# Experts' first product in column tiles of 64, and PE's chunk loop written out

### What does this kernel compute?

```python
x = x + _L0_conv_ref(_ln_c(x), L0_conv_w)
t = _to_tokens(x)
# _L0_ffn_ref(_ln_t(t), ...), with xf of 8192 x 64:
probs = softmax(xf @ gate_w + gate_b)
top2_vals, top2_idx = top_k(probs, 2)
cw = zeros((N, 8)).at[arange(N)[:, None], top2_idx].add(top2_vals)
for w1, b1, w2, b2, we in experts:      # w1 64 x 128, w2 128 x 64
    h = gelu(xf @ w1 + b1)
    acc = acc + we[:, None] * (h @ w2 + b2)
t = t + acc
```

### What was edited?

The first product's four matmuls of 128 columns become eight of 64 columns: for each half of the weights and each half of the tokens, the lower 64 hidden units go to PSUM partitions 0 to 63 and the upper 64 to partitions 64 to 127 of the same bank. PE's loop over the chunks 1 to 6 becomes a Python loop, so its instructions are written out with constant addresses and wait values. The other engines keep their loops.

```diff
@@ -1075,8 +1075,12 @@
                     pe.wait_ge(gelu_done, n - 1)
                 for w_half in (w_hi, w_lo):
                     for r in range(2):
-                        last = pe.matmul(bank(H + 2 * (u % 2) + r), w_half[:, u * HIDDEN:(u + 1) * HIDDEN],
-                                         xT[:, ds(c * CTOK + r * W, W)], start=(w_half is w_hi), stop=(w_half is w_lo))
+                        at = (H + 2 * (u % 2) + r) * W
+                        for q in range(2):
+                            last = pe.matmul(ps[q * CH:(q + 1) * CH, at:at + W],
+                                             w_half[:, u * HIDDEN + q * CH:u * HIDDEN + (q + 1) * CH],
+                                             xT[:, ds(c * CTOK + r * W, W)], start=(w_half is w_hi),
+                                             stop=(w_half is w_lo))
                 last.then_inc(g1_done, 1)
 
             def second_product(c, u):
@@ -1128,7 +1132,7 @@
             logits(3)
             transpose_gates(0)
             ffn(0, first=True)
-            with pe.Fori(1, NCH - 1) as c:
+            for c in range(1, NCH - 1):
                 ffn(c)
             ffn(NCH - 1, gates=False)
             for u in range(UNITS - G2_LAG, UNITS):
```

### What did one profiled run look like?

How to read it: one execution, slowest core, us unless ns; L and a number is a source line. 1 busy time by engine, 2 the same in 40 slices (tenths; PEclk the granted TensorE clock), 3 DMA queues, 4 the chain that set the end, 5 groups by cost and what they waited for, 6 DMA issues and landing times.

```text
span 215.8 us, 3603 instructions
## 1 busy us (share of the span) xinstructions
PE 183.6 (85%) x958; PEld 71.8 (33%) x958; DVE 146.8 (68%) x459; ACT 116.6 (54%) x153; POOL 124.9 (58%) x117
## 2 busy tenths in 40 slices
PE   2966297877756397989999999999999999999990
PEld 2954134434556243422222222222222222222220
DVE  0899999999977996387484584684683683344352
ACT  2439713170078474449665665665666656656640
POOL 7697225767253251346766576566567557666763
PEclk9999859699978769999999999999999999999997
DMA  6940000000000038658479479299298198397101
GB/s 187 308 70 3 0 2 2 2 0 0 3 0 0 0 102 169 134 122 181 96 162 205 96 171 205 60 199 211 72 206 181 65 206 172 87 198 162 52 0 49
DMA packets 16316, 22.33 MB, mean 103 GB/s; under 512 B 2344, under 2 KB 8112, under 8 KB 16304
## 3 DMA queue, kind: packets, MB, share of 16 engines
q1 hardware_dynamic: 16144, 22.04, 45.4%
q10 hardware_dynamic: 160, 0.15, 0.2%
HBM read 19.82 MB, written 2.36 MB: 103 GB/s over the span
## 4 chain that ended last, share of the span: by engine, by line
PE 51%; DVE 27%; DMA 9%; issue 6%; ACT 3%; SPq 1%; DVEq 1%; POOLq 1%; POOL 1%; ACTq 0%
PE ps L1093 26%; PE ps L1078 24%; DMA gbc<-gate_rows 6%; DVE ssum L615 3%; DVE xn L702 3%; DVE xn L721 3%; DVE xn L627 3%; DMA cw<-in_conv_w 2%; DVE w_lo L675 2%; DVE y_sb L854 1%; DVE gbc L698 1%; ACT hl L490 1%; DVE topi L815 1%; DVE work L727 1%; ACT work L419 1%
## 5 line engine op out<-in xcount | busy, mean ns | idle before, releaser
L400 POOL TENSOR_TENSOR x<-x,y_sb 128x512 f32 (+1 forms) x63 | 80.1, 1271 | 52.2 <-DVE y_sb L854 51.4
L543 ACT ACTIVATE work<-ps,bias_sb,w_back 128x1024 f32<-128x1024 f32 x64 | 76.9, 1204 | 49.7 <-PE ps L1078 49.6
L854 DVE SCALAR_TENSOR_TENSOR y_sb<-ps,bias_sb,gbc 128x512 f32<-128x512 f32 x64 | 47.9, 750 | 53.2 <-PE ps L1093 42.9
L1093 PE MATMUL ps<-work,w_sb 128*64 128x512 f32 x256 | 68.8, 617 | 1.2 <-DVE y_sb L854 1.1
L1078 PE MATMUL ps<-xT,w_hi 128*128 (+1 forms) x128 | 39.6, 392 | 0.0
L1078 PE MATMUL ps<-xT,w_lo 128*128 (+1 forms) x128 | 39.0, 387 | 0.0
L993 PE MATMUL ps<-qpad,cw_bd 128*128 128x512 bf16 x72 | 21.6, 457 | 6.3 <-POOL qpad L355 6.3
L1093 PEld LDWEIGHTS ps<-work,w_sb 128*64 128x64 f32 x256 | 12.8, 135 | 29.0 <-issue 24.2
L1078 PEld LDWEIGHTS ps<-xT,w_hi 128*128 128x128 f16 x128 | 8.3, 100 | 41.7 <-issue 40.6
L355 POOL TENSOR_TENSOR qpad<-work,xn 128x512 bf16<-128x512 f32 (+1 forms) x8 | 10.5, 1310 | 15.9 <-DVE work L727 15.9
L379 POOL TENSOR_TENSOR hl<-xn,hl x8 | 9.2, 1155 | 15.9 <-DVE hl L777 9.0
(11 more groups left out here) (112 smaller groups left out, 182.7 us busy)
## 6 DMA issues: line engine op xcount, KB each, us to landing
gbc<-gate_rows SPq DMA_DIRECT2D x16, 768.0 KB, 10.6
gbc<-gate_rows SPq DMA_DIRECT2D x16, 256.0 KB, 3.9
x_sb<-in_x SPq DMA_DIRECT2D x8, 256.0 KB, 5.0
out<-x SPq DMA_DIRECT2D x8, 256.0 KB, 10.9
w_raw<-in_W SPq DMA_DIRECT2D x2, 256.0 KB, 5.8
w_sb<-in_W SPq DMA_DIRECT2D x1, 256.0 KB
gate_rows<-gateT SPq DMA_DIRECT2D x8, 32.0 KB, 2.0
cw<-in_conv_w ACTq DMA_DIRECT2D x2, 72.0 KB, 4.0
```

The costliest lines, as they stand in the source:

```text
L400: pool.tensor_tensor(x2[:, ds(c * W, W)], x2[:, ds(c * W, W)], y_sb[:, u % H_RING, :], ALU.add).then_inc(added, 1)
L543: act.activation(h_sb[:, u % H_RING, :], bank(H + 2 * (u % 2), 2 * W), ACT.Gelu, bias=b1_sb[:, u:u + 1], scale=w_back[:, u:u + 1]).then_in ...
L854: dve.scalar_tensor_tensor(y_sb[:, u % H_RING, :], bank(Y + u % 2), b2_sb[:, u:u + 1], gbc[:, slot, u, :], ALU.add, ALU.mult).then_inc(wei ...
L1093: last = pe.matmul(ps[r * CH:(r + 1) * CH, (Y + u % 2) * W:(Y + u % 2 + 1) * W], w2_sb[:, u, :], h_sb[:, u % H_RING, r * W:(r + 1) * W], s ...
```

### How fast was the old version?

| | before |
|---|---|
| time, median of 3 runs | 216.85 us (216.72 to 216.9) |
| the profiled execution's own time | 217.73 us |
| its span in the profile | 215.8 us |
| PE busy in the span | 183.6 us, 85% |
| PE weight loads (PEld) | 71.8 us, 33% |
| DVE busy | 146.8 us, 68% |
| ACT busy | 116.6 us, 54% |
| POOL busy | 124.9 us, 58% |
| chain that ended last: second product, first product | 26%, 24% of the span |
| granted TensorE clock, mean | 0.945 |

### Faster or slower?

Run time went down by 4.4%.

| | before | after |
|---|---|---|
| time, median | 216.83 us (216.72 to 216.9, 4 executions) | 207.03 us (206.52 to 208.74, 4 executions) |
| the profiled execution's own time | 217.73 us | 207.22 us |
| its span | 215.8 us | 205.4 us |
| PE busy | 183.6 us, 85% | 170.1 us, 83% |
| PE weight loads | 71.8 us, 33% | 86.0 us, 42% |

The ratio is 0.9563, 95% interval 0.9507 to 0.9618: the kernel is 9.8 us faster.

What follows compares the result with a forecast made beforehand. The prediction took PE to bound the expert stage. Saving 0.20 us of 1.98 us per expert of one chunk, over some 56 experts, was counted as 11 us off 216.83 us, giving 206.0 us, range 201 to 216.

Steps and rivals of the forecast that it cites:

- PE bounds the expert stage: From about 100 to 208 us PE binds at 1.98 us per expert of one chunk; ACT, POOL and DVE follow.
- a passage between tile shapes: Between PE's two products, changing tiling 128x128 to 128x64 and back drains the array; 0.27 us per expert, at most 15 us.
- The halves of 64 columns run side by side: In the first product, the eight f16 matmuls run two by two, in the same 0.86 us as the second product's.
- the way to a slower kernel that was named: First product's halves don't overlap: 1.7 us, kernel about 258 us; half overlap about 235; chance of slower 0.16.
- Writing out PE's loop over the chunks gives nothing: On PE, the unlooped instructions bring no gain, since the last chunk, outside the loop, takes the same 1.98 us.
- The gain per unit: On PE, 0.20 us saved per expert of one chunk, giving 1.78 us each and 11 us in all.
- the gates' copies would have "just enough" time: The gates' copies, issued for 3.03 us per chunk, have a few microseconds less before they are needed, thought just enough.

### Why was the prediction right, and where a term was off?

The forecast was 206.0 us in a range of 201 to 216; the kernel took 207.03 us, 9.8 us less than before.

**PE bounds the expert stage: right.** In the chain of waits before, almost all of 100 to 208 us is the first product (0.97 us) and the second (1.01 us) in turn. Shortening them moved the end, with ACT, POOL and DVE doing the same work as before.

**The main cause of the gain: a passage between tile shapes cost 0.11 to 0.15 us each time, two passages per unit (one expert of one chunk); right, and shown.** The prediction took 0.853 us of each product as streaming (4 times 512 columns at a granted clock of 1.00, 2.4 GHz) and the 0.27 us that the two products take beyond it as a drain of the array at the passage from 128x128 to 128x64 and back. With one shape for both products each took 0.86 us, the untouched second product too. With the second product widened to 128 columns like the first, and made for half of the tokens only so that it streams as long, each took 0.86 us as well. So what counts is that the shape stays the same, not that it is narrow. The Trainium skill, "TensorEngine Tiling (Array Packing)", Key Properties, states it: "Changing tiling mode (not just tile) drains the TensorE". By that rule the cost falls away for any two products of one mode, and these two traces agree, at 0.26 us per unit. That the hole is the array emptying itself, and not some other cost of the passage, is the page's word; the traces show when it comes and how long it is, and that the next weights are not loaded before it.

**The halves of 64 columns run side by side: right.** Eight matmuls took 0.86 us; one after another they would have taken about 1.7 us, the way to a slower kernel that was named. Twice the instructions were not a limit either.

**Writing out PE's loop over the chunks gives nothing: right.** With that alone the kernel took 217.86 us against 217.21 us, ratio 1.0025 with an interval of 1.0001 to 1.005.

**The gain per unit was sized too small.** The prediction counted 0.20 us of the possible 0.27, with gaps for the added instructions. There are no such gaps: 1.98 us became 1.72. Once in each chunk the gates' transpose and the first product after it take 0.23 and 0.98 us, where those before took 0.23 and 0.86; this takes back some of it, 0.12 us a chunk. Without waits PE's last product comes 13.8 us earlier (210.81 to 197.00 us, measured with the gates' copies halved), where 11 were counted.

**The step that failed: the gates' copies would have "just enough" time.** The gates of a chunk are written to memory by one transfer of 32 KB and then read back over the partitions, 2 MB, before DVE needs them. The time was not enough. With the full copies PE's last product ended at 199.80 us, 11.0 us earlier and not 13.8: 2.8 us were given back in new waits. DVE waited for a copy four times between 125 and 197 us, 10.2 us in all, where it waited for none in this stretch before; most of that was taken up by the buffers, but the longest wait, 3.5 us, held PE's next product up for 1.53 us. With only half of the bytes copied in the chunks 2 to 7 these waits were gone and the kernel took 204.29 us (ratio 0.9412, against 0.9563 of the whole change). The prediction had the 3.03 us in which the copies are issued, but no time for the write ahead of them and none for their landing. The copies landed as before (10.6 and 3.9 us before, 9.9 and 4.0 after), but the 32 KB write went from 2.0 to 4.2 us, as at 14.1 us per chunk it is issued while the last chunk's transfers still run. How much of the waits is the longer write and how much the shorter chunk is not shown. The last wait also left POOL behind: it ended its additions 2.2 us after PE's last product, where that was 1.6 us before. 11.0 less 0.6 us are the 10.4 us between the spans, 215.8 and 205.4. These differences are good to about half a microsecond: with the loop written out and the products as before, PE's last product ended at 210.31 us.

A gain counted 2.8 us too low and a loss of 3.3 us not counted largely cancel. This is why the total came within 1.03 us, and no merit of the sum.

### What carries over to other kernels?

Where products of different width stand in turn on PE, compare a step of the chain with its columns at the granted clock. A remainder that vanishes between like products (here 0.26 us per pair of passages) is the price of changing the tile shape, and giving all of them one shape removed it here, even at twice the instructions of the first product. The matmuls split into two column halves cost no time with the halves issued in turn. When the bounding engine becomes faster, follow every transfer once round its loop at the new pace, the small ones too: here a 32 KB write behind large reads went from 2.0 to 4.2 us while the reads kept their time. And read when an engine ends from the timeline, since the chain of waits leaves an engine as soon as another one decides the end.

### What did the runs show of the hardware that was not expected?

- The gates' transpose (fp32, 64 columns) is shown with the same 128x64 tiles as the products, yet the first product after it takes 0.98 us and not 0.86. Between two products 128 columns wide it took 0.11 us and the product after it 0.86 to 0.88. In the kernel before, where a 64-column product stood ahead of it and a 128-column one behind it, it took 0.23 us and the product after it 0.86. It behaves as if it were not of the column-tiled shape. No run changed the transpose, so this is a reading of the traces and not shown.
- A weight load of 64 columns took longer than one of 128: 111 to 112 ns against 99 to 100 (f16, mean of 256 and 128 loads). The Trainium skill, "TensorEngine Tiling (Array Packing)", Restrictions, says that column tiling and Fast Weight Load, a faster way of loading weights, exclude each other. That the narrower load takes longer is in line with it, but no run switched this alone. It cost nothing here, as the loads lie under the matmuls (0.86 us for the eight).
